# A two-layer graph network on one core: SyncE's queue reordered in the second layer, and the middle stage's sums loaded at once with part of its adding on GpSimd

## What was changed

In layer 1, the window of group i + 1 is loaded in step 2 of `refill(i)` and not behind all of it; the last step's factors are loaded in step 0 of the next refill, behind the index load of that step; `store_end` stands in step 4. In the middle stage, the sums of all 20 chunks are loaded at once in four transfers (2, 4, 7 and 7 chunks) into `h_all`, which is otherwise idle there; Pool adds degree times shift to the residual in `x_all` in two instructions per chunk; DVE multiplies the sums by the scale and adds Pool's result, in place of a multiply, an add and five multiply-adds. A few semaphores of the start are merged into others; those lines are left out.

```diff
--- before.py
+++ after.py
@@ -135,7 +135,8 @@
 
 
         x_all = sb("x_all", [P, NT * C])
-        h_all = sb("h_all", [P, NT * C])
+        h_all = sb("h_all", [P, NT * C1])
+        s_all = h_all[0:NP, :].rearrange("p (n c) -> p n c", c=C1)
         xs = [sb(f"xs{b}", [NP, CHC]) for b in range(2)]
         xT = [sb(f"xT{b}", [C1, CH * P]) for b in range(2)]
         u_st = [sb(f"u_st{b}", [P, CHC]) for b in range(2)]
@@ -197,8 +198,7 @@
         wa_in = sem("wa_in")
         const_ready = sem("const_ready")
         bias_rows = sem("bias_rows")
-        identb_ready = sem("identb_ready")
-        repeat_ready, we_spread = sem("repeat_ready"), sem("we_spread")
+        we_spread = sem("we_spread")
         first_out, param_in, dst_in, xall_in = (sem(n) for n in ("first_out", "param_in", "dst_in", "xall_in"))
         base_cast, base_bc, rel_ready, we_ready = (sem(n) for n in ("base_cast", "base_bc", "rel_ready", "we_ready"))
 
@@ -258,7 +258,8 @@
         LOADED = ((G, G, 2 * G + 1), (G, G, G))
 
         msg_squared, msg_added = sem("msg_squared"), sem("msg_added")
-        s_in = [sem(f"s_in{b}") for b in range(2)]
+        S_PARTS = (0, 2, 6, 13, NCH)
+        s_in = [sem(f"s_in{m}") for m in range(len(S_PARTS) - 1)]
         y_scaled, y_added, y_ready = (sem(n) for n in ("y_scaled", "y_added", "y_ready"))
         h1_out = [sem(f"h1_out{b}") for b in range(2)]
         bases_out, base_clipped = sem("bases_out"), sem("base_clipped")
@@ -514,28 +515,19 @@
             def general_part(k):
                 in_general(sp, k, (lambda: general_zero(k), lambda t: general_loads(k, t)) + (general_end,) * k)
 
-            def load_sums(c, b):
-                sp.dma_start(s_ch[b][:, :, :].rearrange("p a b -> p (a b)"), sums_v[0][:, bass.ds(c * CH * C1, CH * C1)])\
-                  .then_inc(s_in[b], 16)
-
-            def next_sums(c, i, b):
-                if not (isinstance(c, int) and c + 2 >= NCH):
-                    sp.wait_ge(y_ready, c + 1)
-                    load_sums(c + 2, b)
-
             def store_h1(c, i, b):
                 sp.wait_ge(norm_done, c + 1)
                 sp.dma_start(h1_v[:, bass.ds(c * CHC, CHC)], xs[b][:, :]).then_inc(h1_out[b], 16)
 
             def middle_chunk(*at):
-                lagging(next_sums, 0, *at)
                 lagging(lambda *a: store_u(1, *a), 2, *at)
                 lagging(store_h1, 0, *at)
 
             general_part(0)
             sp.wait_ge(L0.sums_out, 16 * (N_ZEROS + G))
-            for b in range(2):
-                load_sums(b, b)
+            for m in range(len(s_in)):
+                tiles = slice(S_PARTS[m] * CH * C1, S_PARTS[m + 1] * CH * C1)
+                sp.dma_start(h_all[0:NP, tiles], sums_v[0][:, tiles]).then_inc(s_in[m], 16)
             over_chunks(sp, middle_chunk, 2)
 
 
@@ -570,31 +562,33 @@
             sp.dma_start(h1_win, h1_dram[bass.ds(base, P), :]).then_inc(L1.win_in, 16)
             load_window(1)
 
-            def refill(i, end, store):
+            def refill(i, first, end, store, more):
 
                 for j in range(STEPS):
 
                     sp.wait_ge(L1.rows_used, ONE + STEPS * (i - 1) + j + 1)
                     load_indices(1, i, j)
-                    if j:
+                    if not (first and j == 0):
 
                         sp.wait_ge(P_out, ONE + STEPS * (i - 1) + j)
-                        load_factors(i, j - 1)
+                        if j:
+                            load_factors(i, j - 1)
+                        else:
+                            load_factors(i - 1, STEPS - 1)
                     if j == 1 and end:
                         load_end(i - 2)
-                sp.wait_ge(P_out, ONE + STEPS * i)
-                load_factors(i, STEPS - 1)
-                if store:
-                    store_end(i - 3)
-
-            refill(1, False, False)
-            load_window(2)
-            refill(2, True, False)
-            load_window(3)
+                    if j == 2 and more:
+                        load_window(i + 1)
+                    if j == 4 and store:
+                        store_end(i - 3)
+
+            refill(1, True, False, False, True)
+            refill(2, False, True, False, True)
             with sp.Fori(3, G - 1) as i:
-                refill(i, True, True)
-                load_window(i + 1)
-            refill(G - 1, True, True)
+                refill(i, False, True, True, True)
+            refill(G - 1, False, True, True, False)
+            sp.wait_ge(P_out, ONE + STEPS * (G - 1))
+            load_factors(G - 1, STEPS - 1)
             load_end(G - 2)
             store_end(G - 3)
             load_end(G - 1)
@@ -651,7 +645,21 @@
                             out=x_all[:, tile * C:(tile + 1) * C], out_offset=None, in_=x,
                             in_offset=bass.IndirectOffsetOnAxis(ap=idx_first[:, g, j * ST + t:j * ST + t + 1], axis=0))\
                           .then_inc(first_rows[g], 16)
+            def add_shifts():
+                pool.wait_ge(rows_read, 2)
+                for c in range(NCH):
+                    if c in S_PARTS:
+                        pool.wait_ge(s_in[S_PARTS.index(c)], 16)
+                    part = r1[c % 2][:, :]
+                    pool.tensor_tensor(part.rearrange("p (a b) -> p a b", b=C), rows[:, 1, :].unsqueeze(1).to_broadcast([NP, CH, C]),
+                                       s_all[:, c * CH:(c + 1) * CH, C:C1].to_broadcast([NP, CH, C]), ALU.mult).then_inc(y_added, 1)
+                    pool.wait_ge(y_added, 2 * c + 1)
+                    xt = x_all[0:NP, c * CHC:(c + 1) * CHC]
+                    pool.tensor_tensor(xt, xt, part, ALU.add).then_inc(y_added, 1)
+
             for k in range(2):
+                if k == 1:
+                    add_shifts()
                 for b in range(2):
                     pool.wait_ge(u_out[b], 16 * (NCH // 2) * (k + 1))
                 LOADS = (1 - EARLY, G - EARLY + 1)[k]
@@ -1812,16 +1820,13 @@
 
             def message_sums(c, i, b):
 
-                dve.wait_ge(s_in[b], 16 * (i + 1))
+                if c in S_PARTS:
+                    dve.wait_ge(s_in[S_PARTS.index(c)], 16)
                 y3 = y_ch[b][:, :].rearrange("p (a b) -> p a b", b=C)
-                step(nc.vector.tensor_tensor(y3, s_ch[b][:, :, 0:C], rows[:, 0, :].unsqueeze(1).to_broadcast([NP, CH, C]), ALU.mult),
+                step(nc.vector.tensor_tensor(y3, s_all[:, c * CH:(c + 1) * CH, 0:C], rows[:, 0, :].unsqueeze(1).to_broadcast([NP, CH, C]), ALU.mult),
                      y_scaled, c + 1)
-                step(nc.vector.tensor_tensor(y_ch[b][:, :], y_ch[b][:, :], x_all[0:NP, bass.ds(c * CHC, CHC)], ALU.add), y_added, c + 1)
-                for j in range(CH):
-                    last = nc.vector.scalar_tensor_tensor(y3[:, j, :], rows[:, 1, :], s_ch[b][:, j, C:C1], y3[:, j, :],
-                                                          ALU.mult, ALU.add)
-                step(last, y_ready, c + 1)
-
+                dve.wait_ge(y_added, 2 * c + 2)
+                step(nc.vector.tensor_tensor(y_ch[b][:, :], y_ch[b][:, :], x_all[0:NP, c * CHC:(c + 1) * CHC], ALU.add), y_ready, c + 1)
             def middle_chunk(*at):
                 lagging(message_sums, 0, *at)
                 lagging(lambda c, i, b: norm_stats(0, c, b), 0, *at)
@@ -1837,7 +1842,8 @@
             coefficients_of_sums(ps[0:C, 7, 0:1], ps[0:C, 7, 1:2], E, GM, BM)
             dve.wait_ge(xn_done, NT)
             spread(2)
-            over_chunks(dve, middle_chunk)
+            for c in range(NCH):
+                middle_chunk(c, c // 2, c % 2)
             edges(1)
             general_part(1)
```

More of the change, by code:

```diff
@@ L744, in _ @@
             pe.wait_ge(param_in, 16 * N_PARAMS)
-            pe.wait_ge(repeat_ready, 1)
+            pe.wait_ge(bias_rows, 2)
             nc.tensor.matmul(ps[0:RB, 5, 0:C], repeat, we_in[:, :], start=True, stop=True).then_inc(we_spread, 1)
@@ L788, in _ @@
             pe.wait_ge(we_ready, 1)
-            pe.wait_ge(identb_ready, 1)
+            pe.wait_ge(base_cast, 2)
             attributes_T(0)
@@ L1131, in _ @@
                     act.wait_ge(const_ready, N_CONSTS)
-                    nc.scalar.copy(ident_b[:, :], ident[:, :]).then_inc(identb_ready, 1)
+                    nc.scalar.copy(ident_b[:, :], ident[:, :]).then_inc(base_cast, 1)
             def coefficient_root(n):
@@ L1403, in _ @@
             nc.vector.tensor_copy(repeat.rearrange("p (t k) -> p t k", k=KE),
-                                  ident[0:KE, 0:KE].unsqueeze(1).to_broadcast([KE, RB // KE, KE])).then_inc(repeat_ready, 1)
+                                  ident[0:KE, 0:KE].unsqueeze(1).to_broadcast([KE, RB // KE, KE])).then_inc(bias_rows, 1)
             dve.wait_ge(dst_in, 32)
```

## What the kernel has to compute

```python
def layer0(x, edge_index, edge_attr, ...):
    node_feat = _mlp(x, W_node, ...)              # relu(h W + b), then normalised over all nodes
    edge_feat = _mlp(edge_attr, W_edge, ...)
    message = concatenate([x[row], x[col], edge_feat], axis=1)
    message = _mlp(message, W_msg, ...)           # normalised over all edges: scale and shift known at the end
    return segment_sum(message, col) + node_feat

def layer1(h, ..., drop_mask, src, dst):
    e = concatenate([h[src], h[dst]], axis=-1)
    e = (relu(e @ Wm1 + bm1) @ Wm2 + bm2) * drop_mask
    m = segment_sum(e, dst)
    return relu(concatenate([h, m]) @ Wu1 + bu1) @ Wu2 + bu2

x = _layernorm(x + layer0(x, ...), axis=-1)       # the middle stage of the kernel ends here
x = _layernorm(x + layer1(x, ...), axis=-1)
```

## Baseline

| | before |
|---|---|
| median of 3 runs | 8354.23 us (8353.39 to 8357.56) |
| the profiled execution | 8357.62 us |
| its span in the profile | 8355.9 us |
| Pool (POOL) busy | 5918.6 us, 71% |
| TensorE (PE) busy | 6806.4 us, 81% |
| VectorE (DVE) / ScalarE (ACT) busy | 3767.8 us / 3410.6 us |
| chain that ended last, by engine | PE 38%, POOL 30%, issue 14%, DMA 9%, SPq 8% |
| in it by line | POOL grows L667 29%; SPq L543 6%; DMA h_all<-h_rows 3%; DMA s_ch<-sums 1% |
| 4300 to 8300 us (layer 1) | PE busy 3120.04 us, granted clock 0.85, DMA share 0.30 |
| 700 to 3900 us (layer 0) | PE busy 2819.91 us, granted clock 0.93, 2555 gathers |
| 3975 to 4060 us (middle) | PE busy 51.92 us, granted clock 0.50, DVE 65.71 us, POOL 0.00 us, DMA share 0.33 |

### Its profile

How to read it: one execution, slowest core, us unless ns; L and a number is a source line. 1 busy time by engine, 2 the same in 40 slices (tenths; PEclk the granted TensorE clock), 3 DMA queues, 4 the chain that set the end, 5 groups by cost and what they waited for, 6 DMA issues and landing times.

```text
span 8355.9 us, 200244 instructions
## 1 busy us (share of the span) xinstructions
PE 6806.4 (81%) x67998; PEld 6534.1 (78%) x67998; DVE 3767.8 (45%) x9009; ACT 3410.6 (41%) x6092; POOL 5918.6 (71%) x6267
## 2 busy tenths in 40 slices
PE   7777799999999877777677777777777777777777
PEld 7666689999999877777677777777777777777777
DVE  2799977667777544444422222222222222222222
ACT  3577766666666544444322222222222222222222
POOL 7777777777777777776376666666666666666666
PEclk9999999999999887887688888888888888888888
DMA  5433345555555444444333333223323332233332
GB/s 149 128 102 102 94 137 152 151 151 152 151 151 152 136 123 124 123 124 111 103 80 77 77 77 77 76 76 77 77 76 77 77 77 76 76 76 77 77 77 69
DMA packets 804246, 866.85 MB, mean 104 GB/s; under 512 B 425580, under 2 KB 701708, under 8 KB 804208
## 3 DMA queue, kind: packets, MB, share of 16 engines
q0 software_dynamic: 200000, 307.60, 15.3%
q1 hardware_dynamic: 433646, 361.06, 15.0%
q10 hardware_dynamic: 170562, 197.71, 8.4%
HBM read 673.25 MB, written 192.45 MB: 104 GB/s over the span
## 4 chain that ended last, share of the span: by engine, by line
PE 38%; POOL 30%; issue 14%; DMA 9%; SPq 8%; DVE 1%; POOLq 0%; ACT 0%; DVEq 0%; ACTq 0%
POOL grows L667 29%; PE ps L978 11%; PE ps L986 8%; PE ps L976 7%; PE ps L823 7%; SPq L543 6%; DMA h_all<-h_rows 3%; DMA grows<-source_rows,idx 3%; PE ps L815 2%; DMA idx<-in_src 2%; DVE hm L1645 1%; POOL x_all L650 1%; DMA s_ch<-sums 1%; PE ps L958 1%; SPq L562 1%
## 5 line engine op out<-in xcount | busy, mean ns | idle before, releaser
L667 POOL DMA_INDIRECT grows<-source_rows,idx x6175 | 5845.1, 947 | 2381.0 <-issue 1806.1
L823 PE MATMUL ps<-hm,onehot 128*128 128x97 f32 (+1 forms) x12500 | 1701.7, 285 | 241.7 <-ACT hm L1219 241.3
L1178 ACT COPY onehotT<-ps 128x640 bf16<-128x640 bf16 x1252 | 857.4, 685 | 2320.8 <-PE ps L815 2305.1
L823 PEld LDWEIGHTS ps<-hm,onehot 128*128 128x128 f32 x12500 | 1567.5, 200 | 260.3 <-ACT hm L1219 258.0
L1645 DVE TENSOR_TENSOR hm<-ps,pre 128x480 f32<-128x480 f32 x625 | 411.2, 658 | 2859.3 <-PE ps L986 2859.3
L978 PE MATMUL ps<-ident,grows 128*96 128x128 f32 x6250 | 1442.3, 317 | 0.0
L976 PE MATMUL ps<-onehotT,win 128*96 128x128 bf16 x9375 | 1156.6, 238 | 6.8 <-DMA grows<-source_rows,idx 6.0
L1571 DVE TENSOR_TENSOR onehot<-ps,rel 128x640 f32<-128x640 f32 x1254 | 1030.6, 822 | 198.6 <-PE ps L823 149.1
L1148 ACT ACTIVATE heT<-ps,cols 96x640 f32<-96x640 f32 x1251 | 962.1, 789 | 188.9 <-DVE ea L1518 165.2
L976 PEld LDWEIGHTS ps<-onehotT,win 128*96 128x96 bf16 x9375 | 1002.2, 139 | 12.6 <-issue 6.5
L978 PEld LDWEIGHTS ps<-ident,grows 128*96 128x96 f32 x6250 | 895.3, 187 | 0.0
(11 more groups left out here) (188 smaller groups left out, 7081.5 us busy)
## 6 DMA issues: line engine op xcount, KB each, us to landing
pre<-gathered_queue ACTq DMA_DIRECT2D x625, 240.0 KB
pre<-in_edge_attr SPq DMA_DIRECT2D x625, 240.0 KB, 2.5
gathered_queue<-grows SPq DMA_DIRECT2D x610, 240.0 KB
grows<-source_rows,idx POOLq DMA_INDIRECT x6175
idx<-in_src SPq DMA_DIRECT2D x1235, 2.5 KB
eas<-in_edge_attr ACTq DMA_DIRECT2D x251, 50.0 KB
h_all<-h_rows SPq DMA_DIRECT2D x250, 48.0 KB, 1.8
source_rows<-u_st SPq DMA_DIRECT2D x40, 234.4 KB
```

Source lines behind the costliest of these rows:

```text
L667: pool.indirect_dma_start(out=grows[:, j, t * C:(t + 1) * C], out_offset=None, in_=srows[k], in_offset=bass.IndirectOffsetOnAxis(ap=idx[:, ...
L823: last = nc.tensor.matmul(ps[:, 6, 0:WIDTH[k]], onehot[:, j, t * P:(t + 1) * P], hm[:, j, t, 0:WIDTH[k]], start=False, stop=(j == STEPS - ...
L1178: nc.scalar.copy(onehotT[:, j, :], flat_b[:, 2 * bank * BANK:2 * bank * BANK + ST * P]).then_inc(s.T_copied, 1)
```

## On the chip

The kernel now needs 4.2% less time.

The changed kernel takes 8003.22 us (median of 4 runs, 7998.61 to 8004.89) against 8355.9 us (median of 4 runs) for the kernel before, measured beside it: a ratio of 0.9577, 95% interval 0.956 to 0.9593. It is 352.7 us faster, and 13 us above the upper end of the predicted range.

The account below looks back on a forecast made before the run. The prediction took layer 1 to be bound by Pool's gathers, with an index wait each group. From 8354 us it took 395 (410 less 15) for layer 1 and 15 for the middle: 7944 us, range 7900 to 7990 us.

Parts of the forecast that it names:

- both moves: Layer 1: earlier window load and step-0 index load ahead of the last factors; Pool's boundary wait, 3.3 us a group, should vanish.
- bound by Pool's gathers: Layer 1 before the change: Pool's gathers set the time, with a further stop for indices of 3.3 us a group.
- The term of 410 us: Layer 1: Pool's vanished index waits save 3.3 us at each of 124 group boundaries, 410 us.
- 1.23 us a gather: Layer 1 after the change: Pool's remaining pace, 30.8 us a group, still above TensorE's 26.7.
- The 15 us taken back: Layer 1: deducted from the 410 us for residual waits and a longer end behind the last gather.
- The middle's 15 us: Middle stage: twenty chunks at about 4.5 to 5 us, not 5.78, would save 15 to 25 us; counted as 15.
- The warning that stores queue behind one large load: Middle stage: stores now queue behind one large load of sums, so only 15 us of 15 to 25 was counted.
- The way to the other side: Layer 1: TensorE's clock falls from 0.85 to 0.6, kernel about 8800 us; chance of slower by over 0.2%: 0.03.

Follow-up runs that it names:

- layer 1's new order alone: The kernel before with only the change's `refill` and its calls taken over, the middle stage as before; 8011.12 us, ratio 0.9587.

## Afterwards

### Why the prediction was wrong in its size and in one of its causes

**The direction, the place and the new bound were right.** The prediction was 7944 us, 7900 to 7990; the time is 8003.22 us. It had layer 1 fall to the pace at which Pool can issue its gathers one behind the other, and it did: Pool's waits for indices went from 388 us to none and the first-to-last gather time from 4242.5 to 3901.9 us.

**The main cause is the early window load, and not the index load beside it.** The prediction gave both moves as the reason. With only the window load moved to step 2 of a group's five steps the kernel took 8008.64 us against 8356.59 before; with only the index load of the first step moved ahead of the last factors, and the window load left behind them, it took 8355.07 us. Before, TensorE stood some 7.5 us in each group (25 tiles of edges) of 34.1 us, waiting for the load of its window (the 128 destination rows it falls into), a load that SP could issue only behind the previous group's last factors, a store, and two reads of a base from memory. That loop of VectorE, SP and TensorE set the group's time. Pool's 3 us wait was its echo: an index slot is refilled only when TensorE has used that step, so Pool's wait moved to another step's indices when the index load of step 0 came earlier. The statement that layer 1 was "bound by Pool's gathers" thus failed for the kernel before: Pool stood waiting in each group, and taking its index load forward gave nothing. It is true only of the changed one, since TensorE's remaining 26.7 us a group lies under Pool's 31.2.

**The term of 410 us, layer 1's gain from Pool's vanished waits, was mis-sized; it is 340.6 us.** Two steps in it were off. First, the 388.2 us put down to index transfers covered 155 gaps, and each holds the ordinary pause of 0.305 us that every other gather has before it (846.3 us over 2776 gaps). Removing the wait leaves that pause: 155 x 0.305 = 47 us stay. The same slip gave 1.23 us a gather, from dividing those 846.3 us by all 2931 gathers; the measured pitch is 1.248. Second, 388.2 us over 117 groups (4300 to 8300 us) was stretched to 124, but layer 1's whole total, from the first gather on, is 540.8 - 152.0 = 388.8 us, so the groups before 4300 us had hardly any. These rows are the waits of the kernel before over all of layer 1; the 152.0 us is the middle stage, ahead of the first gather:

```profile
POOL grows L667 <- issue: 904.5, 2967, 0.3
POOL grows L667 <- DMA idx<-in_src: 540.8, 158, 152.0
```

388.8 - 157 x 0.305 = 340.9 us, which is the measured 340.6. The 15 us taken back for residual waits and a longer tail were not needed either: the tail became 8.9 us shorter, as TensorE now stands close behind the gathers.

**The middle's 15 us came to 1.6.** The prediction had a chunk (5 x 125 nodes) go from 5.78 us to 4.5 to 5 us, as VectorE does less and a loop of copy, projection and transposes needs 4.3 us. The 4.3 us came only once GpSimd was done at about 4013 us; beside its adding a chunk took 5.24 us. The warning that stores queue behind one large load was right in effect, but its price was taken as small: ScalarE waited 18.3 us for the first chunk's store. With the sums loaded from ScalarE's queue the waits still summed to 15.6 us and the time was 8004.64 us; with 67 of 100 tiles of sums left out the wait was gone and the middle was 14.0 us shorter. So it is the traffic of the load and not its place in one queue.

What the prediction missed is what a chunk waited for before: not that loop, but its load of sums. The chain of the kernel before (start, duration) has it:

```profile
3977.54 8.62 DMA s_ch<-sums
3986.19 0.67 DVE y_ch L1817
3986.99 0.67 DVE y_ch L1819
3987.69 1.25 DVE y_ch L1821 x5
3989.10 8.58 DMA s_ch<-sums
```

A load lands 8.6 us after its issue, VectorE's work on it takes 2.9 us, and only then is the next one issued into that buffer: 11.5 us for the two chunks whose buffers take turns, 5.76 us each. And the load is slow because the stage's transfers seem to run at a ceiling. In the steady part of the middle before, and while the sums load after, the DMA view has the queue at about a third of the 16 engines, at 124 and 129 GB/s (queue, packets, MB, share; kernel before, 3975 to 4060 us):

```profile
q1 hardware_dynamic: 5691, 10.55, 32.7%
```

In the changed kernel the share stays at 0.31 to 0.32 in every 10 us from 3960 to 4070 us, at 99 to 136 GB/s. The change saves no bytes: loads of sums and the two stores of each chunk are 14.45 MB in either kernel, an estimated 117 us at the 124 GB/s of before, of a stage of 133 us.

The Trainium skill, page "DMA: Bandwidth & Descriptors", section "Why a DMA increments its semaphore by 16 and not by 1", says that a transfer issued by SP or ScalarE runs on the largest number of engines up to 16 that divides the slowest dimension of both its sides; for the 125 partitions here that is 5 of 16, 31%. The trace agrees, within 1.5 points (32.7% before; 31.2% from 3968 to 3994 us after). The kernel before also shows transfers of 128 partitions, the mask factors loaded behind the middle, of nearly the same size (240.0 KB against 234.4 and 236.8): from 4082 to 4086 us, where they run with the end of the last stores beside them, the engines' share is 0.88 to 1.00 and they move 248 to 300 GB/s. So the third is no limit of the engines as a whole. That the number of partitions makes it is argued from these rows; this stage was not run with another split.

**TensorE's clock did not fall.** The way to the other side was that short pauses in every step would lower the granted clock from 0.85. It rose to 0.94. In the kernel before, TensorE stood idle from 5012.8 to 5020.2 us; behind that pause its clock was 0.50 (1.2 GHz, the lower of its two levels) until 5024.5 us, where the same two products took 0.69 us and not 0.41, and it was 1.00 from 5025 us on. In the changed kernel the pauses from 4300 to 7950 us are at most 2.5 us.

**What stays open.** The whole change's median is 7.9 us below that of layer 1's new order alone, and its four times (7998.61 to 8004.89 us) all lie below the other's four (8008.45 to 8012.70). But the two profiled executions differ by 3.6 us, only 1.4 of them in the middle, and four runs of one kernel spread over 4 to 7 us. Whether the new middle brings more than these 1 to 2 us is not settled.

### What to carry to other kernels

When two engines wait once in each round, find the one whose wait is inside a closed loop: move each suspected load alone, and the wait that merely echoes moves on to another slot and saves nothing. In an in-order queue, issue a load that another engine's first step needs as soon as its own buffer is free, ahead of waits for later products and of slow register reads. When a stage's transfers are at a ceiling, merging them into one gains nothing, and what is stored next waits behind it, in the same queue or another. When a wait's total is turned into a gain, take off the ordinary pause that each gap keeps, and read the total over the whole stage and not from a window stretched to it.

### What the runs showed of the hardware

**VectorE and GpSimd slow each other.** VectorE's add of two 125 x 480 float32 tiles took 0.66 us before and takes 1.33 to 1.54 us while GpSimd works on SBUF; a 125 x 5 add takes up to 0.60 us and not 0.17. GpSimd's own two instructions take 1.0 and 1.2 us alone and up to 1.5 and 1.6 us beside VectorE. From the timeline of the changed kernel:

```profile
3975.80 1.57 POOL L658 TENSOR_TENSOR x_all<-x_all,r 125x480 f32<-125x480 f32 x1
...
3976.35 1.54 DVE L1829 TENSOR_TENSOR y_ch<-y_ch,x_all 125x480 f32<-125x480 f32 x1
```

After GpSimd is done at about 4013 us, the same VectorE instruction is back at 0.66 us. The Trainium skill, page "SBUF — State Buffer", section "SBUF: two separate sides", says that a VectorE instruction with two SBUF inputs and a GpSimd instruction that reads SBUF take one shared port pair in turn, as an exclusive lock for a whole instruction. The trace agrees: VectorE's add above ends at 3977.89 us, 0.52 us behind the end of GpSimd's at 3977.37, so most of its 0.66 us of work came after it. So the work taken off VectorE to GpSimd came back in full while both were at work: a chunk took 5.24 us, against 4.93 us in the first chunks before, where the load of sums did not yet hold it.

**Reading a window's base, the number of its first row, from memory into SP's registers is slow**: two loads of some 1.2 and 0.64 us, close to 3 us from the previous transfer's issue to the next. Two of them stood in the loop of every group.
